# The softmax sums of a chunked learning-attention kernel: from a VectorE reduction to accumulator outputs of ScalarE's exponentials

## The chip, the cores and the metric

The kernel runs on the 8 cores of one Trainium2 chip. Each core takes one of the 8 batch rows and does the same program on it; the cores exchange nothing. The metric is the device time of one execution in microseconds (us), that of the slowest core. Smaller is better.

## What is computed

For every batch row of 1024 tokens with 128 features: a layer norm, then the sum of the input, an attention whose weights are learned as it goes, and a routed feed-forward of 8 experts. The attention has 16 heads. It walks over chunks of 64 tokens, and each chunk changes the two 64x64 matrices of every head:

```python
def step(carry, xs):
    W_in, W_out = carry
    qi, ki, vi, li, lo, wi, wo = xs
    p_q = jax.nn.softmax(jnp.einsum('bnhd,bDhd->bnhD', qi, W_in), axis=1)
    o = jnp.einsum('bnhD,bDhd->bnhd', p_q, W_out)
    p = jax.nn.softmax(jnp.einsum('bnhd,bDhd->bnhD', ki, W_in), axis=1)
    grad_out = jnp.einsum('bnhD,bnhd->bDhd', -p, vi)
    a = jnp.einsum('bDhd,bnhd->bnhD', W_out, vi)
    s = jnp.sum(p * a, axis=-1, keepdims=True)
    g_z = -(p * a - p * s)
    grad_in = jnp.einsum('bnhd,bnhD->bDhd', ki, g_z)
    W_in = wi[:, None, :, None] * W_in - li[:, None, :, None] * grad_in
    W_out = wo[:, None, :, None] * W_out - lo[:, None, :, None] * grad_out
    return ((W_in, W_out), o)
```

Both softmaxes go over the tokens of the chunk (axis 1 of b, n, h, D), so there is one sum for every head and every D, for queries and for keys.

## The kernel before

**Units and slots.** There are 16 chunks and 4 quads of heads (a quad is 4 heads), so 64 units, numbered `r`: chunk `r // 4`, quad `r % 4`. Every engine's program is a loop over 66 slots, and in slot `s` it does the softmax part of unit `s`, the first half of the learning of unit `s - 1` and the second half of unit `s - 2`. The feed-forward, the projections and the router fill the slots in between: pieces of them are named by slot in tables. The last unit of a quad's learning that somebody needs is number 59. Order on an engine is the order in which the program is written; between engines there are counting semaphores, written by hand.

**One unit through the engines.** With the names of the code and the lines of the kernel before:

1. TensorE multiplies the old output state by the output projection (`map_ps`) and makes the scores `z_ps`, both in PSUM (`b_zm` in the profile; lines 780 and 783, recorded as L607). It first waits for `exp_ready` and `map_ready` of the unit before, because it writes over the PSUM banks that ScalarE reads.
2. VectorE takes the negated maximum `nmax` (L1036): 4 values a partition, two heads' queries and two heads' keys.
3. ScalarE does four exponentials `exp_z(r, n)`, n = 0 to 3, of 128 partitions by 64 tokens each (L531), two, then the copy `p_tok` of the unit before (L560), then two more, then the copy `out_map` (L568) that raises `map_ready`. Behind these, in the same slot, come a tanh or a copy of the projections (L504 or L513) and the two relus of an expert's half (L525).
4. VectorE, in between, does the learning of the units before: `kv` (L1051), the two products with their row sums `pa_tok`, `s_tok` (L1058), the addition to the state (L1070), the two halves of `g_tok` (L1075). Then it sums the four exponentials, `esum` (L1080), and takes the reciprocals `erec` (L1084). Small steps of the layer norm, the rates and the router (`small_work(slot, place)`) stand between these, at place 1 between the sum and the reciprocal. Behind the reciprocal comes the silu of a projection (L988), if the slot has one.
5. GpSimd scales the state by its decay (L430) and then multiplies the exponentials by the reciprocals, `pz` (L439).
6. TensorE, in the next slot, transposes the keys' half of `pz` (L827) after the score products, the products for `a` and the two gradients (`b_ag`) and two transposes (L823, L824). In two slots of every eight it also multiplies `pz` with `out_map` (`attend`, `b_y`), ahead of these transposes. Then it goes on to projections (`b_proj`), one half of an expert's first matrix (`b_up`, in the last 15 slots in turn with `b_proj`), and one token tile of an expert's second matrix (`b_exp`).

The buffers `ez`, `esum` and `erec` have two places each, taken in turn by `r % 2`.

Of the kernel before, what the change touches and what calls it, by code (L numbers as in the profile page):

```python
# [7 lines left out]
ACT = mybir.ActivationFunctionType  # L8
AX = mybir.AxisListType
# [10 lines left out]
def build(nc, x, wqT, wkT, wvT, w1, w2, b2, front_pack, row_pack, state_pack, woT, out):  # L20
# [24 lines left out]
    with ctx:  # L45
# [6 lines left out]
        def sem(name):  # L52
            return ctx.enter_context(nc.semaphore(name))
# [65 lines left out]
        nmax = sb("nmax", [P, 2, 4])  # L119
        ez = sb("ez", [P, 2, 4, CHUNK])  # L120
        esum = sb("esum", [P, 2, 4])
# [18 lines left out]
        z_ps = b_zm[:, :, 0:2 * CHUNK].rearrange("p b (a n) -> p b a n", a=2)  # L140
# [55 lines left out]
        z_mm = sem("z_mm")  # L196
        max_ready = sem("max_ready")
        exp_ready = sem("exp_ready")
        esum_ready = sem("esum_ready")
        erec_ready = sem("erec_ready")  # L200
        p_ready = sem("p_ready")
        a_mm = sem("a_mm")
# [105 lines left out]
        def live(r):  # L308
            return 0 <= r < UNITS
# [142 lines left out]
        def _(eng):  # L452
# [75 lines left out]

            def exp_z(r, n):

                return eng.activation(ez[:, r % 2, n], z_ps[:, n % 2, n // 2], ACT.Exp, bias=nmax[:, r % 2, n:n + 1])  # L531

            for n in range(3):
                split_hi(n)
# [12 lines left out]
            for slot in range(SLOTS):  # L547
                if live(r := slot):

                    eng.wait_ge(max_ready, r + 1)  # L550
                    if r >= 2:
                        eng.wait_ge(p_ready, r - 1)
                    for n in range(2):
                        exp_z(r, n)
                if learns(r := slot - 1):

                    eng.wait_ge(pT_mm, r + 1)
                    if r >= 2:
                        eng.wait_ge(grad_mm, r - 1)
                    eng.activation(p_tok[:, r % 2], pT_ps.rearrange("p (h d) -> p h d", h=2), ACT.Copy).then_inc(p_tok_ready, 1)  # L560
                if live(r := slot):
                    exp_z(r, 2)
                    exp_z(r, 3).then_inc(exp_ready, 1)

                    if r >= 2 * QUADS:
                        eng.wait_ge(attn_mm, attended(r))
                    _, _, k, _, odd = unit_of(r)
                    eng.activation(out_map[:, odd, 2 * k:2 * k + 2], map_ps, ACT.Copy).then_inc(map_ready, 1)  # L568
                for g in range(GROUPS):
                    if slot == SPREAD_SLOT[g] + g:  # L570
                        copy_rates(g)
                for pair in first_pairs_at(slot)[:1]:
                    tanh_qk(0, pair)
                if slot in GATE_T_SLOT:
                    copy_gateT(GATE_T_SLOT.index(slot))
                if slot == 0:
                    tanh_rates(0)
                if slot < QUADS:
                    copy_first_v(slot)
                for pair in first_pairs_at(slot)[1:]:  # L580
                    tanh_qk(0, pair)
                if slot == 0:
                    split_hi(5)
                if at := proj_at(slot):
                    step, pair, is_v = at
                    if is_v:
                        copy_v(step, pair)
                    else:
                        tanh_qk(step, pair)
                for g in range(GROUPS):  # L590
                    if slot == EXP_SLOT[g]:
                        exp_router(g)
                if slot == T_SLOT:
                    hi_xnT(2)
                if slot == T_SLOT + 1:
                    copy_xnT(2)
                if slot == LOGITS_SLOT:
                    tanh_rates(1)
                for i in ups_at(slot):
                    relu(i)  # L600
                if 1 <= slot <= E:
                    split_hi(QKV_SPLITS + slot - 1)
# [267 lines left out]
        def _(eng):  # L870
# [142 lines left out]
            def small_work(slot, place):  # L1013
                at = slot, place
                if at in LN_AT:
                    layernorm(1, LN_AT[at])
                if at in RATE_AT:
                    rate_means(1, RATE_AT[at])
                for g in range(GROUPS):
                    if at in GATES_AT[g]:  # L1020
                        gates(g, GATES_AT[g][at])
# [10 lines left out]
            for slot in range(SLOTS):  # L1032
                if live(r := slot):

                    eng.wait_ge(z_mm, r + 1)
                    eng.tensor_reduce(nmax[:, r % 2].rearrange("p (a b) -> p b a", b=2), z_ps, AX.X, ALU.max, negate=True)\  # L1036
                        .then_inc(max_ready, 1)
                if slot * 2 + FIRST_PAIRS <= PAIRS:
                    silu(0, slot * 2 + FIRST_PAIRS - 1)
                small_work(slot, 0)  # L1040
                for i in ys_at(slot - 1)[-1:]:
                    add_expert(i)
                if learns(r := slot - 1):

                    step, c, k, _, _ = unit_of(r)
                    eng.wait_ge(kv_mm, r + 1)
                    if c == 0 and k == 0 and step % 2 == 0:
                        eng.wait_ge(rates_ready, step // 2 + 1)
                    if r >= 2:
                        eng.wait_ge(grad_mm, r - 1)  # L1050
                    eng.tensor_tensor(kv[:, r % 2].rearrange("p a s d -> p (a s) d"),  # L1051
                                      kv_ps.rearrange("p (a d) -> p a d", d=CHUNK),
                                      lr_s[:, k, :, step * SC + c].unsqueeze(2).broadcast_to([P, 4, CHUNK]),
                                      ALU.mult).then_inc(kv_ready, 1)

                    eng.wait_ge(p_tok_ready, r + 1)
                    for h in range(2):
                        op = eng.tensor_tensor_reduce(out=pa_tok[:, h], in0=a_ps[:, h], in1=p_tok[:, r % 2, h], scale=1.0,  # L1058
                                                      scalar=0.0, op0=ALU.mult, op1=ALU.add,
                                                      accum_out=s_tok[:, r % 2, h:h + 1])  # L1060
                    op.then_inc(s_ready, 1)
                if learns(r := slot - 2):

                    _, _, k, _, _ = unit_of(r)
                    eng.wait_ge(grad_mm, r + 1)
                    eng.wait_ge(decayed, r + 1)
                    if learns(r + 1):
                        eng.wait_ge(p_tok_ready, r + 2)
                    blocks = states[:, :, 2 * k:2 * k + 2]
                    eng.tensor_tensor(blocks, blocks, grad_ps.rearrange("p h i d -> p i h d"), ALU.add).then_inc(state_ready, 1)  # L1070
                if learns(r := slot - 1):

                    eng.wait_ge(s_ready, r + 1)
                    for h in range(2):
                        op = eng.scalar_tensor_tensor(g_tok[:, r % 2, h], a_ps[:, h], s_tok[:, r % 2, h:h + 1],  # L1075
                                                      p_tok[:, r % 2, h], ALU.subtract, ALU.mult)
                    op.then_inc(g_ready, 1)
                if live(r := slot):
                    eng.wait_ge(exp_ready, r + 1)
                    eng.tensor_reduce(esum[:, r % 2], ez[:, r % 2], AX.X, ALU.add).then_inc(esum_ready, 1)  # L1080
                small_work(slot, 1)
                if live(r := slot):
                    eng.wait_ge(esum_ready, r + 1)
                    eng.reciprocal(erec[:, r % 2], esum[:, r % 2]).then_inc(erec_ready, 1)  # L1084
                for pair in first_pairs_at(slot)[:1]:
                    silu(0, pair)
                small_work(slot, 2)
                if slot == 0:
                    for n in range(RATE_LINKS):
                        rate_means(0, n)  # L1090
                    bias_router(0)
                if (at := proj_at(slot)) and not at[2]:
                    silu(at[0], at[1])
                small_work(slot, 3)
                if slot == T_SLOT:
                    split_xnT(2)
                if slot == ROUTE_SLOT:
                    bias_router(1)
                if live(r := slot - 1) and r % (2 * QUADS) == 2 * QUADS - 1:
                    add_attention(r // (2 * QUADS), (ys_at(slot - 1) or [-1])[-1] + 1)  # L1100
                for i in ys_at(slot)[:-1]:
                    add_expert(i)
# [52 lines left out]
```

## Time and profile before

| what | us |
|---|---|
| median of 3 runs | 281.0 (280.98 to 281.87) |
| the profiled execution, its own time | 281.75 |
| its span, slowest core (core 5) | 279.7 |
| spans of the 8 cores | 276.3 to 279.7 |
| TensorE matmul busy | 263.2 (94%) |
| VectorE busy | 206.0 (74%) |
| ScalarE busy | 177.6 (63%) |
| GpSimd busy | 100.0 (36%) |

The profiled execution is one of the runs of this program. Its span is the time from the first to the last recorded instruction on the slowest core; 2.05 us lie around it. The mean clock granted to TensorE is 0.976 to 1.000 of full speed on the 8 cores. A busy share says how much of the span an engine had something in it; for TensorE it counts pipelined matmuls from start to end, so that short waits between them can hide in it. Idle time of an engine is told with what ended it: the instruction of another engine whose semaphore came last.

### The profile page before, as it was taken

To read this page: it belongs to the slowest core of one execution; us is meant where nothing else is said; L and a number is where in the kernel's file an instruction comes from. 1 tells how busy PE (TensorE), PEld (TensorE's weight loads), DVE (VectorE), ACT (ScalarE), POOL (GpSimd) and SP (SyncE) were. 2 spreads that over 40 slices of the span, in tenths; PEclk is the share of its full clock that TensorE was granted. 3 is DMA by queue.
4 is the path that set the end of the run, shared out by engine and by line. 5 is a ranking of instruction groups with operands and counts; after the bars stand their busy time and mean duration, and the time that the engine had idled before them with its cause. 6 is when DMAs were issued, how large, how long until landed. Compare 5 with 4: busy or idle time off the path is not lost.

```text
span 279.7 us, 10916 instructions; the slowest of 8 cores (276.3 to 279.7 us)
## 1 busy us (share of the span) xinstructions
PE 263.2 (94%) x4168; PEld 239.1 (85%) x4168; DVE 206.0 (74%) x850; ACT 177.6 (63%) x606; POOL 100.0 (36%) x152
## 2 busy tenths in 40 slices
PE   3789587999999999999999999999999999999996
PEld 2558576899999889999989989999999998989995
DVE  2644788869877988768789778778878788778642
ACT  2465767766775686556766666566656666566661
POOL 2432458555333232322344233223333234224200
PEclk9999999999999999999999999999999999999999
DMA  6998001300000000000000000000000000000000
GB/s 175 216 299 246 2 2 43 81 33 1 7 2 2 4 2 19 4 2 4 2 2 2 5 2 12 12 4 4 2 2 2 4 2 22 4 4 2 2 2 19
DMA packets 7874, 8.80 MB, mean 31 GB/s; under 512 B 2632, under 2 KB 4880, under 8 KB 7824
## 3 DMA queue, kind: packets, MB, share of 16 engines
q1 hardware_dynamic: 7600, 7.87, 10.6%
q8 instruction: 34, 0.56, 0.8%
q10 hardware_dynamic: 224, 0.24, 0.3%
q14 instruction: 16, 0.13, 0.2%
HBM read 7.59 MB, written 0.52 MB: 29 GB/s over the span
## 4 chain that ended last, share of the span: by engine, by line
PE 81%; DVE 6%; issue 4%; SPq 3%; DMA 3%; POOL 1%; ACT 1%; POOLq 0%; DVEq 0%
PE b_exp L607 20%; PE b_up L607 14%; PE b_zm L607 12%; PE b_proj L607 11%; PE b_y L607 8%; PE b_ag L607 6%; PE b_ag L823 5%; DMA wo_s<-in_woT 3%; PE b_ag L827 2%; PE b_ag L824 2%; SPq L361 2%; POOL pz L439 1%; SPq L351 1%; DVE g_tok L1075 1%; DVE nmax L1036 1%
## 5 line engine op out<-in xcount | busy, mean ns | idle before, releaser
L531 ACT ACTIVATE ez<-b_zm,nmax 128x64 f32<-128x64 f32 x256 | 66.8, 320 | 64.8 <-DVE nmax L1036 64.8
L439 POOL TENSOR_TENSOR pz<-ez,erec 128x256 f32<-128x256 f32 x64 | 39.5, 617 | 140.9 <-DVE erec L1084 140.9
L607 PE MATMUL b_exp<-w_s,hbuf 128*128 128x128 f32 x504 | 66.8, 275 | 0.0
L607 PEld LDWEIGHTS b_exp<-w_s,hbuf 128*128 128x128 f32 x504 | 61.6, 191 | 0.3 <-issue 0.2
L525 ACT ACTIVATE hbuf<-b_up,front_s 128x256 f32<-128x256 f32 x112 | 48.5, 501 | 1.4 <-PE b_up L607 1.3
L1036 DVE TENSOR_REDUCE nmax<-b_zm 128x4 f32<-128x256 f32 x64 | 27.1, 423 | 29.2 <-PE b_zm L607 29.0
L430 POOL TENSOR_TENSOR states<-states,rates 128x256 f32<-128x256 f32 x60 | 37.4, 624 | 14.5 <-PE b_ag L607 11.5
L1051 DVE TENSOR_TENSOR kv<-b_ag,rates 128x256 f32<-128x256 f32 x60 | 25.4, 424 | 18.2 <-PE b_ag L824 16.2
L607 PE MATMUL b_zm<-wo_s,states 64*64 64x128 f32 x512 | 29.0, 297 | 4.8 <-DVE qkT L988 3.4
L607 PE MATMUL b_up<-xnT_hi,w_hi 128*128 128x256 f32 x112 | 32.4, 290 | 0.0
L607 PE MATMUL b_up<-xnT_hi,w_lo 128*128 128x256 f32 x112 | 31.5, 281 | 0.0
L607 PE MATMUL b_up<-xnT_lo,w_hi 128*128 128x256 f32 x112 | 31.3, 279 | 0.0
L1075 DVE SCALAR_TENSOR_TENSOR g_tok<-b_ag,s_tok,p_tok 128x64 f32<-128x64 f32 x120 | 28.2, 276 | 0.0
L1080 DVE TENSOR_REDUCE esum<-ez 128x4 f32<-128x256 f32 x64 | 26.2, 409 | 2.3 <-ACT ez L531 2.3
L568 ACT ACTIVATE out_map<-b_zm 128x256 f32<-128x256 f32 x64 | 26.0, 406 | 0.0
L560 ACT ACTIVATE p_tok<-b_ag 128x128 f32<-128x128 f32 x60 | 16.7, 279 | 14.4 <-PE b_ag L827 14.4
L607 PE MATMUL b_zm<-qkT,states 64*64 64x128 f32 x512 | 25.8, 271 | 0.0
L1058 DVE CUSTOM_DVE_ANT_0 pa_tok<-b_ag,p_tok 128x64 f32<-128x64 f32 x120 | 22.2, 222 | 4.8 <-ACT p_tok L560 2.1
L1070 DVE TENSOR_TENSOR states<-states,b_ag 128x256 f32<-128x256 f32 x60 | 25.0, 416 | 0.1
L607 PEld LDWEIGHTS b_zm<-wo_s,states 64*64 64x64 f32 x512 | 13.5, 132 | 12.7 <-DVE qkT L988 3.8
L1003 DVE SCALAR_TENSOR_TENSOR res<-b_exp,gate,res 128x128 f32<-128x128 f32 x63 | 21.6, 343 | 2.9 <-PE b_exp L607 2.8
L607 PEld LDWEIGHTS b_up<-xnT_hi,w_hi 128*128 128x128 f32 x112 | 21.2, 189 | 1.3 <-issue 1.2
(152 smaller groups left out, 615.9 us busy)
## 6 DMA issues: line engine op xcount, KB each, us to landing
raw_ring<-in_w SPq DMA_DIRECT2D x6, 256.0 KB, 2.8
res<-in_x SPq DMA_DIRECT2D x2, 256.0 KB, 4.0
qkT<-in_wqT SPq DMA_DIRECT2D x2, 256.0 KB, 5.5
qkT<-in_wkT SPq DMA_DIRECT2D x2, 256.0 KB, 5.4
qkT<-in_wvT SPq DMA_DIRECT2D x2, 256.0 KB, 6.7
states<-in_state_pack SPq DMA_DIRECT2D x8, 64.0 KB, 5.4
wo_s<-in_woT SPq DMA_DIRECT2D x1, 512.0 KB, 7.4
qkT<-in_w SPq DMA_DIRECT2D x2, 256.0 KB, 8.0
```

The costliest lines, as they stand in the source:

```text
L430: eng.tensor_tensor(states[:, 0:2, bs], states[:, 0:2, bs], wd_s[:, :, bs, step * SC + c].unsqueeze(3).broadcast_to([P, 2, 2, CHUNK]), ALU ...
L439: eng.tensor_tensor(pz[:, r // QUADS % 2, r % QUADS], ez[:, r % 2], erec[:, r % 2].unsqueeze(2).broadcast_to([P, 4, CHUNK]), ALU.mult).the ...
L525: op = eng.activation(hbuf[:, e % 2, ft], up_bank(i)[:, n * TOK:(n + 1) * TOK], ACT.Relu, bias=b1_s[:, e * FT + ft:e * FT + ft + 1])
L531: return eng.activation(ez[:, r % 2, n], z_ps[:, n % 2, n // 2], ACT.Exp, bias=nmax[:, r % 2, n:n + 1])
L568: eng.activation(out_map[:, odd, 2 * k:2 * k + 2], map_ps, ACT.Copy).then_inc(map_ready, 1)
L607: return eng.matmul(o, a, b, start=start, stop=stop, **kw)
L1036: eng.tensor_reduce(nmax[:, r % 2].rearrange("p (a b) -> p b a", b=2), z_ps, AX.X, ALU.max, negate=True)\
L1051: eng.tensor_tensor(kv[:, r % 2].rearrange("p a s d -> p (a s) d"), kv_ps.rearrange("p (a d) -> p a d", d=CHUNK), lr_s[:, k, :, step * SC ...
L1058: op = eng.tensor_tensor_reduce(out=pa_tok[:, h], in0=a_ps[:, h], in1=p_tok[:, r % 2, h], scale=1.0, scalar=0.0, op0=ALU.mult, op1=ALU.add ...
L1070: eng.tensor_tensor(blocks, blocks, grad_ps.rearrange("p h i d -> p i h d"), ALU.add).then_inc(state_ready, 1)
L1075: op = eng.scalar_tensor_tensor(g_tok[:, r % 2, h], a_ps[:, h], s_tok[:, r % 2, h:h + 1], p_tok[:, r % 2, h], ALU.subtract, ALU.mult)
L1080: eng.tensor_reduce(esum[:, r % 2], ez[:, r % 2], AX.X, ALU.add).then_inc(esum_ready, 1)
```

## The change

Each of the four exponentials of a unit writes the sum of its results along the tokens to one column of `esum`, as the accumulator output of the instruction. VectorE's reduction `esum` and its semaphore `esum_ready` are gone; the reciprocal waits for `exp_ready` instead. The small steps of place 1 of a slot now stand ahead of the reciprocal and no longer behind the reduction. Since ScalarE now writes `esum`, which the reciprocal of two units before reads, its first exponential also waits for `erec_ready` of that unit.

```diff
-        esum_ready = sem("esum_ready")
...
-                return eng.activation(ez[:, r % 2, n], z_ps[:, n % 2, n // 2], ACT.Exp, bias=nmax[:, r % 2, n:n + 1])
+                return eng.activation(ez[:, r % 2, n], z_ps[:, n % 2, n // 2], ACT.Exp, bias=nmax[:, r % 2, n:n + 1],
+                                      accum_out=esum[:, r % 2, n:n + 1])
...
                     if r >= 2:
                         eng.wait_ge(p_ready, r - 1)
+                        eng.wait_ge(erec_ready, r - 1)
                     for n in range(2):
                         exp_z(r, n)
...
                     op.then_inc(g_ready, 1)
+                small_work(slot, 1)
                 if live(r := slot):
                     eng.wait_ge(exp_ready, r + 1)
-                    eng.tensor_reduce(esum[:, r % 2], ez[:, r % 2], AX.X, ALU.add).then_inc(esum_ready, 1)
-                small_work(slot, 1)
-                if live(r := slot):
-                    eng.wait_ge(esum_ready, r + 1)
                     eng.reciprocal(erec[:, r % 2], esum[:, r % 2]).then_inc(erec_ready, 1)
```

VectorE's program has 64 instructions fewer. In slot 16 the last step of the second layer norm (`xn`, four instructions) stands at place 1. Before:

```order
248 L1070 TENSOR_TENSOR states<-states,b_ag 128x2x128 [waits p_tok_ready,decayed,grad_mm]
249 L1075 SCALAR_TENSOR_TENSOR g_tok<-b_ag,s_tok,p_tok 128x64 [waits s_ready]
250 L1075 SCALAR_TENSOR_TENSOR g_tok<-b_ag,s_tok,p_tok 128x64
251 L1080 TENSOR_REDUCE esum<-ez 128x4 [waits exp_ready]
252 L906 TENSOR_SCALAR xn<-res,mean,rstd 128x128 [waits ln_chain]
253 L906 TENSOR_SCALAR xn<-res,mean,rstd 128x128 x3
254 L1084 RECIPROCAL erec<-esum 128x4 [waits esum_ready]
```

The same place on VectorE in the changed kernel, whose lines are numbered one higher or two lower:

```order
232 L1071 TENSOR_TENSOR states<-states,b_ag 128x2x128 [waits p_tok_ready,decayed,grad_mm]
233 L1076 SCALAR_TENSOR_TENSOR g_tok<-b_ag,s_tok,p_tok 128x64 [waits s_ready]
234 L1076 SCALAR_TENSOR_TENSOR g_tok<-b_ag,s_tok,p_tok 128x64
235 L907 TENSOR_SCALAR xn<-res,mean,rstd 128x128 [waits ln_chain]
236 L907 TENSOR_SCALAR xn<-res,mean,rstd 128x128 x3
237 L1082 RECIPROCAL erec<-esum 128x4 [waits exp_ready]
```

The reduction is gone from between `g_tok` and the layer norm's step; the order of the rest is the same. On ScalarE, in slot 52 (the first in which an expert's half lies in the bank `b_proj`), before:

```order
453 L531 ACTIVATE ez<-b_zm,nmax 128x64 [waits p_ready,max_ready]
454 L531 ACTIVATE ez<-b_zm,nmax 128x64
455 L560 ACTIVATE p_tok<-b_ag 128x128 [waits grad_mm,pT_mm]
456 L531 ACTIVATE ez<-b_zm,nmax 128x64 x2
457 L568 ACTIVATE out_map<-b_zm 128x256 [waits attn_mm]
458 L525 ACTIVATE hbuf<-b_proj,front_s 128x256 [waits y_mm,up_mm]
```

And in the changed kernel:

```order
453 L530 ACTIVATE ez,esum<-b_zm,nmax 128x64 [waits erec_ready,p_ready,max_ready]
454 L530 ACTIVATE ez,esum<-b_zm,nmax 128x64
455 L561 ACTIVATE p_tok<-b_ag 128x128 [waits grad_mm,pT_mm]
456 L530 ACTIVATE ez,esum<-b_zm,nmax 128x64 x2
457 L569 ACTIVATE out_map<-b_zm 128x256 [waits attn_mm]
458 L524 ACTIVATE hbuf<-b_proj,front_s 128x256 [waits y_mm,up_mm]
```

No instruction moves there; the four exponentials get a second output, and the first of them a third semaphore.

## Rows read from the trace of the kernel before

**Rows 1.** The page: busy us of each engine, share of the span, instructions.
```profile
PE 263.2 (94%) x4168; PEld 239.1 (85%) x4168; DVE 206.0 (74%) x850; ACT 177.6 (63%) x606; POOL 100.0 (36%) x152
```

**Rows 2.** Waits of TensorE from 20 us on: releaser, us in total, times, longest.
```profile
PE b_zm L607 <- DVE qkT L988: 3.4, 2, 1.9
PE b_y L607 <- issue: 1.2, 1, 1.2
PE b_ag L827 <- POOL pz L439: 1.0, 3, 0.4
PE b_y L607 <- POOL pz L439: 0.9, 3, 0.4
PE b_zm L607 <- DVE states L1070: 0.4, 1, 0.4
```

**Rows 3.** Groups by line: busy us, mean ns of one | idle before, releaser.
```profile
L531 ACT ACTIVATE ez<-b_zm,nmax 128x64 f32<-128x64 f32 x256 | 66.8, 320 | 64.8 <-DVE nmax L1036 64.8
...
L1080 DVE TENSOR_REDUCE esum<-ez 128x4 f32<-128x256 f32 x64 | 26.2, 409 | 2.3 <-ACT ez L531 2.3
...
L1058 DVE DVE_READ_ACCUMULATOR2_ANT s_tok<- 128x1 f32 x120 | 10.0, 83 | 0.0
```

**Rows 4.** Timeline of ScalarE, slots 29, 52 and 60: start, us, instruction.
```profile
143.46 0.41 ACT L568 ACTIVATE out_map<-b_zm 128x256 f32<-128x256 f32 x1
...
231.10 0.52 ACT L531 ACTIVATE ez<-b_zm,nmax 128x64 f32<-128x64 f32 x2 [0.92 <-DVE nmax L1036]
231.54 0.28 ACT L560 ACTIVATE p_tok<-b_ag 128x128 f32<-128x128 f32 x1
231.72 0.52 ACT L531 ACTIVATE ez<-b_zm,nmax 128x64 f32<-128x64 f32 x2
232.11 0.40 ACT L568 ACTIVATE out_map<-b_zm 128x256 f32<-128x256 f32 x1
...
259.67 0.40 ACT L568 ACTIVATE out_map<-b_zm 128x256 f32<-128x256 f32 x1
```

**Rows 5.** Timeline of TensorE, slots 30, 52, 53 and 61.
```profile
144.55 0.45 PE L607 MATMUL b_zm<-wo_s,states 64*64 64x128 f32 x8
...
229.90 0.45 PE L607 MATMUL b_zm<-wo_s,states 64*64 64x128 f32 x8
...
231.18 0.33 PE L827 MATMUL b_ag<-front_s,pz 128*128 128x128 f32 x1
...
233.04 0.45 PE L607 MATMUL b_zm<-wo_s,states 64*64 64x128 f32 x8
...
260.58 0.45 PE L607 MATMUL b_zm<-wo_s,states 64*64 64x128 f32 x8
```

**Rows 6.** Timeline of VectorE in slot 52.
```profile
231.85 0.22 DVE L1058 CUSTOM_DVE_ANT_0 pa_tok<-b_ag,p_tok 128x64 f32<-128x64 f32 x1
...
232.00 0.22 DVE L1058 CUSTOM_DVE_ANT_0 pa_tok<-b_ag,p_tok 128x64 f32<-128x64 f32 x1
...
232.87 0.41 DVE L1080 TENSOR_REDUCE esum<-ez 128x4 f32<-128x256 f32 x1
233.31 0.18 DVE L1084 RECIPROCAL erec<-esum 128x4 f32<-128x4 f32 x1
```

**Rows 7.** Timeline of GpSimd: slot 5's `pz` and slot 52's.
```profile
48.27 0.62 POOL L439 TENSOR_TENSOR pz<-ez,erec 128x256 f32<-128x256 f32 x1
...
233.57 0.61 POOL L439 TENSOR_TENSOR pz<-ez,erec 128x256 f32<-128x256 f32 x1 [1.86 <-DVE erec L1084]
```

**Rows 8.** Timeline of TensorE: the four waits for `pz` behind 60 us.
```profile
93.77 0.33 PE L827 MATMUL b_ag<-front_s,pz 128*128 128x128 f32 x1 [0.36 <-POOL pz L439]
...
145.80 1.09 PE L607 MATMUL b_y<-out_map,pz 128*64 128x128 f32 x16 [0.24 <-POOL pz L439]
...
237.54 1.09 PE L607 MATMUL b_y<-out_map,pz 128*64 128x128 f32 x16 [0.44 <-POOL pz L439]
...
244.95 1.09 PE L607 MATMUL b_y<-out_map,pz 128*64 128x128 f32 x16 [0.23 <-POOL pz L439]
```

## The prediction

> **What bounds the kernel now.** I read the page first, then the waits of TensorE, then one slot on every engine. The page gives TensorE as busy for 263.2 us, 94% of the span [rows 1]. Busy time alone could hide waits, so the second view is the list of what TensorE waited for from 20 us on: 6.9 us in all, ten times [rows 2]. The third is the timeline of a slot: in slot 52 the score products start at 229.90, those of slot 53 at 233.04, and the matmuls between them follow one another without a hole [rows 5]. So TensorE sets the pace, and another engine is worth only what TensorE waits for it. What the change takes from VectorE is large, 64 reductions, 26.2 us busy [rows 3], but VectorE is 74% busy and waits for TensorE in most slots.
>
> The waits in question are of two kinds. Three times the transpose of `pz` and three times the product with `out_map` wait for GpSimd's `pz`, 1.9 us together [rows 2]; four of the six lie behind 60 us, with 0.36, 0.24, 0.44 and 0.23 us of idle time [rows 8]. The rest is in the first slots, where VectorE is behind: two waits for a silu (3.4 us), one for a state (0.4), and the 1.2 us put down to "issue", which is a wait for `pz` too: GpSimd's `pz` of slot 5 runs from 48.27 to 48.89 [rows 7] and that product comes right behind it.
>
> **The softmax chain of a slot.** The path to `pz` in slot 52: the exponentials end at 231.72 + 0.52 = 232.24 [rows 4]. VectorE gets to the sum only at 232.87, since `g_tok` is in front of it, and the reciprocal starts at 233.31 [rows 6]. GpSimd starts `pz` at 233.57 [rows 7]. The sum is thus not held up by the exponentials but by VectorE's own queue, and its stretch is 233.31 - 232.87 = 0.44 us, handover included.
>
> **Removed: the reduction.** The reciprocal can stand where the reduction stood: 0.44 us earlier. Nothing is late next on the exponentials' side as long as they end, reads included, before VectorE is free, and here 0.63 us lie between.
>
> **Added: the accumulator reads on ScalarE.** No row of ScalarE shows an accumulator output. The nearest row in kind is VectorE's: its own accumulator output is recorded as a second instruction of 83 ns [rows 3]. I expect the same on ScalarE, one read behind each exponential. From below: on VectorE the read costs no time in the queue, since the two products, 0.22 us each, start 0.15 us apart although a read lies between them [rows 6]; so 0 per exponential is possible. Below 0 I exclude: the exponential keeps its elements and its operands. From above: two exponentials of 320 ns each [rows 3] take 0.52 together [rows 4], so one starts 0.20 us behind the other and they overlap by 0.12. A read that lets nothing overlap costs 0.12 + 0.08 = 0.20. I take 0.083, the duration of the nearest row laid on the queue whole, as ScalarE has no row to show that it hides: 4 x 0.083 = 0.33 us a slot, 21 us over 64 slots. ScalarE has the room as a whole: it idles 64.8 us ahead of the first exponentials [rows 3], about 1 us a slot.
>
> On the path these reads fall in two places:
>
> 1. `p_tok` stands behind the first pair. It ends at 231.54 + 0.28 = 231.82, and VectorE's products start at 231.85 [rows 4, 6], so two reads move VectorE's whole queue of the slot by 0.17. The reciprocal then gains 0.44 - 0.17 = 0.27 us. Where TensorE does a product with `out_map` in the slot, `p_tok` waits for TensorE anyway, the two reads are covered, and the gain is 0.44.
> 2. `out_map` stands behind all four. It ends at 232.11 + 0.40 = 232.51 [rows 4], and TensorE may not start the next scores before that. They start at 233.04 [rows 5]: 0.53 us between. A handover takes about 0.08 (reciprocal's end 233.49 to `pz` at 233.57 [rows 6, 7]). So 0.45 us of reads is free here. Slots 51 to 60 are the ten tight ones, since they carry no projection: 0.46 to 0.54 us between, the last of them 260.07 to 260.58 [rows 4, 5]. The room is 0.38 to 0.46, and 0.33 fits. In all other slots the distance is larger, the smallest in slot 29: 143.87 to 144.55, 0.68 us [rows 4, 5]. The two relus behind `out_map` come 0.33 later; the next half of the expert in the same bank waits for them, and wherever it must wait there is more than twice that to spare.
>
> **Moved.** The small steps of place 1 stay where they were between `g_tok` and the reciprocal; only the reduction ahead of them goes. That costs nothing. In slot 16 the reciprocal stands behind four instructions of the layer norm, as before, and comes 0.44 earlier. **The new wait** for `erec_ready` costs nothing: it is for the reciprocal of two slots before, and the wait for `p_ready` beside it is for the GpSimd product that followed that reciprocal. Behind it are queued this slot's exponentials, and VectorE would wait for them, but it is fulfilled a slot earlier. GpSimd and the DMA queues keep their instructions.
>
> **The sum.** Behind 60 us: the wait at 93.77 (slot 16, with a product with `out_map`) had 0.36 idle and a little more hidden in the pipeline; a `pz` 0.44 earlier gives back about 0.4. The waits at 145.80, 237.54 and 244.95 follow plain slots and get a `pz` 0.27 earlier, of 0.24, 0.44 and 0.23: 0.24 + 0.27 + 0.23 = 0.7. Together 1.1, say 1.2 with the hidden part. In the first slots the path goes through VectorE in slots 1 to 4. Each could gain 0.27, 1.1 in all. But ScalarE has tanhs, copies of the rates and high halves of weights queued behind the exponentials there, 0.33 later, and a silu, `kv` or a GpSimd split waits for some of them; I let about half of it go and take 0.5, with 0.1 and 1.2 as bounds. Slots 5 and on only pass this on. The end behind 260 us is TensorE's alone. In all 1.2 + 0.5 = 1.7 us: the span of 279.7 becomes 278.0 and the profiled execution's 281.75 becomes 280.05. The median of the runs is 0.75 below that execution; so 281.0 - 1.7 = 279.3.
>
> **The rivals.**
>
> - **Reads nearly free**, as in VectorE's queue. Then every slot gains 0.44: behind 60 us 0.4 + 0.24 + 0.44 + 0.23, some 1.4, and at the start up to 1.2: 278.4. For it speaks VectorE's own row; against it, that ScalarE's queue need not be built alike.
> - **Slower: ScalarE becomes the path of the late slots.** A read costs 0.20, so four cost 0.80 where 0.38 to 0.46 are free. In the eight of the ten late slots whose `p_tok` does not wait, the next scores wait for `out_map`, some 0.4 us each: +3.2. About ten slots of the middle, which have some 0.7 us of room, lose 0.1 each: +1.0. The reciprocal gains 0.44 - 0.40, so only slot 16's 0.4 and 0.1 at the start are left: 281.0 + 3.7 = 284.7. It decides from about 0.14 a read, where gain and loss are level. For it speaks that a read must come after the last sum is made, which two overlapping instructions may not allow; against it, VectorE's rows, where they overlap. The Trainium skill says in "ScalarE: Activation LUTs", section "What ACT_TABLE_LOAD costs", that back-to-back ACTIVATEs overlap by about 93 ns, and this trace shows 0.12 us; were that lost at every read, the page's figure would give 4 x (0.093 + 0.083) = 0.70 us a slot, an estimate, and a time slower than before as well. "VectorE: DVE Perf Modes", section "Two Vector instructions with no wait between them", counts an operation with an accumulator output as two instructions; this trace agrees, for VectorE, with its row of 83 ns.
> - **In between**: 0.11 to 0.15 a read. The late slots lose 0.05 to 0.2 us each and the gain shrinks: 280.2 to 281.3, around 280.8.
> - **The gain does not arrive**: TensorE's waits for `pz` end no earlier, because GpSimd's queue or a product in front of them takes the time, as in slot 5, where three router steps and a weight split precede `pz`. 281.0.
>
> **How the numbers follow.** Forecast (0.06 to 0.11 a read) 0.50, with 278.7 to 280.1; free reads 0.10; in between 0.13; gain does not arrive 0.09; slower 0.18. A measurement of this kernel can tell about 0.3%, 0.84 us, from no change: 280.16 and 281.84 are the bounds. Faster holds the first two: 0.60. Same holds most of the next two: 0.21. Slower 0.19. The likeliest time is 279.3. The range goes from 278.2, just under the free reads, to 282.3, which takes in the case in between and the mild part of the slower one, and leaves most of its 0.18 outside.
>
> **What would show it.** Right: a second ScalarE row at the exponentials' line, x256 and near 83 ns; a pair of exponentials that takes 0.6 to 0.7; reciprocals some 0.27 us nearer to the slot's scores in plain slots; no waits of TensorE for `pz` at slots 16, 30 and 56, and a third to a half of that at slot 54 left; slots 51 to 60 still about 3.06 to 3.14 apart. Wrong: waits of `b_zm` for `out_map` in the late slots, which means reads above 0.11; or exponentials of 0.32 that are as close as before, which means free reads; or waits for `pz` that stay although the reciprocals come earlier.

## The result and the profile after

The changed kernel takes 280.16 us, median of 22 runs, where the kernel before takes 282.36 us beside it, also in 22 runs. The ratio is 0.9926, 95% interval 0.9906 to 0.9947: 2.1 us of 282 less, between 1.5 and 2.6. The medians take in all runs; the ratio, here and below, leaves out the slow ones, in which the cores of a die show a lower granted clock (up to 316.5 us here). The forecast was 1.7 us less. The absolute 279.3 lies 0.9 below the measured median, since the kernel before came out at 282.4 in these runs and not at 281.0.

The page of the profile after, busy times by engine:

```profile
span 277.7 us, 11108 instructions; the slowest of 8 cores (274.6 to 277.7 us)
...
PE 261.0 (94%) x4168; PEld 237.6 (86%) x4168; DVE 181.3 (65%) x786; ACT 198.8 (72%) x862; POOL 100.6 (36%) x152
```

VectorE has lost 24.7 us of busy time and ScalarE has gained 21.2, against [rows 1]. TensorE has the same 4168 matmuls as before. The groups of ScalarE (busy us, mean ns | idle before, releaser), against [rows 3]:

```profile
L530 ACT ACTIVATE ez<-b_zm,nmax 128x64 f32<-128x64 f32 x256 | 78.7, 319 | 50.6 <-DVE nmax L1037 50.5
L530 ACT ACTIVATION_READ_ACCUMULATOR ez<-b_zm,nmax 128x1 f32 x256 | 53.6, 209 | 0.0
```

Each exponential is followed by a read of its own, 209 ns long, two and a half times VectorE's 83. What counts is the distance in the queue. ScalarE in slot 52 (start, us, instruction), against [rows 4]:

```profile
229.80 0.32 ACT L530 ACTIVATE ez<-b_zm,nmax 128x64 f32<-128x64 f32 x1 [0.60 <-DVE nmax L1037]
230.01 0.19 ACT L530 ACTIVATION_READ_ACCUMULATOR ez<-b_zm,nmax 128x1 f32 x1
230.10 0.31 ACT L530 ACTIVATE ez<-b_zm,nmax 128x64 f32<-128x64 f32 x1
...
230.39 0.28 ACT L561 ACTIVATE p_tok<-b_ag 128x128 f32<-128x128 f32 x1
...
231.12 0.41 ACT L569 ACTIVATE out_map<-b_zm 128x256 f32<-128x256 f32 x1
```

From the exponential to its read it is 0.21 us, from the read to the next exponential 0.09. Two exponentials were 0.20 apart before, now 0.30: a read takes 0.09 us of the queue, and the rest of its 0.21 us overlaps the neighbours. From the first exponential to `out_map` it was 232.11 - 231.10 = 1.01 us, now 1.32: four reads, 0.31 as these rounded rows show, 0.37 by the four steps of 0.09. (Most of the missing 0.06 is at `p_tok`, which before came 0.03 us late, when TensorE's transpose was done, and now doesn't wait.) VectorE, GpSimd and TensorE in the same slot, against [rows 5, 6, 7]:

```profile
231.32 0.47 DVE L1076 SCALAR_TENSOR_TENSOR g_tok<-b_ag,s_tok,p_tok 128x64 f32<-128x64 f32 x2
231.71 0.17 DVE L1082 RECIPROCAL erec<-esum 128x4 f32<-128x4 f32 x1
```

```profile
231.96 0.61 POOL L438 TENSOR_TENSOR pz<-ez,erec 128x256 f32<-128x256 f32 x1 [1.83 <-DVE erec L1082]
```

```profile
228.61 0.45 PE L608 MATMUL b_zm<-wo_s,states 64*64 64x128 f32 x8
...
231.67 0.45 PE L608 MATMUL b_zm<-wo_s,states 64*64 64x128 f32 x8
```

The slot's scores start at 228.61, so the reciprocal comes 3.10 us behind them; before it was 233.31 - 229.90 = 3.41. That is 0.31 earlier. The copy `out_map` ends at 231.12 + 0.41 = 231.53, and the next scores start 0.14 us later; before, 0.53 us lay between. In the changed kernel this distance is 0.14 to 0.15 us in all eight plain late slots (those of slots 51 to 60 without a product with `out_map`; these products are in slots 54 and 56), and so is it in slot 4 of either kernel. So 0.14 us is what the handover from `out_map` to the scores takes, and a distance of that size is a wait, also where the list of waits doesn't show one. TensorE's waits from 20 us on, against [rows 2]:

```profile
PE b_zm L608 <- DVE qkT L989: 3.0, 2, 1.7
PE b_y L608 <- issue: 1.0, 1, 1.0
PE b_zm L608 <- ACT out_map L569: 0.8, 1, 0.8
PE b_exp L608 <- issue: 0.2, 1, 0.2
```

The 1.9 us of waits for `pz` are gone from the list; the 1.0 us put down to "issue" is still slot 6's wait for `pz`, which ends at 46.83 + 0.62 = 47.45:

```profile
46.83 0.62 POOL L438 TENSOR_TENSOR pz<-ez,erec 128x256 f32<-128x256 f32 x1
```

```profile
41.85 0.45 PE L608 MATMUL b_zm<-wo_s,states 64*64 64x128 f32 x8 [0.81 <-ACT out_map L569]
...
47.55 1.09 PE L608 MATMUL b_y<-out_map,pz 128*64 128x128 f32 x16 [0.95 <-issue]
```

Two new ones stand in it, both behind ScalarE: a wait for `out_map` (slot 5's scores) and one before an expert's product, put down to "issue".

**Where the time went, by slots.** TensorE does a fixed amount of work in a slot, so the distance between the scores of two slots (the first of the eight `b_zm<-wo_s,states` matmuls) shows its waits one by one. The table gives the medians over the 8 cores of the profiled execution, in us. On every core the distance from slot 1 to slot 63 is 244.28 to 244.90 before and 242.97 to 243.17 after, far less scatter than the times have.

| distance | before | after | no sums | reads alone | half |
|---|---|---|---|---|---|
| slots 1 to 7 | 27.18 | 26.14 | 25.38 | 28.04 | 25.77 |
| 4 to 5 | 3.27 | 3.38 | 2.87 | 4.02 | 3.05 |
| 7 to 8 | 4.40 | 4.52 | 4.38 | 4.52 | 4.40 |
| 17 to 18 | 4.74 | 4.42 | 4.42 | 4.77 | 4.52 |
| 30 to 31 | 4.69 | 4.54 | 4.40 | 5.00 | 4.40 |
| 34 to 35 | 4.15 | 4.52 | 4.15 | 4.52 | 4.33 |
| 54 to 55 | 4.54 | 4.25 | 4.12 | 4.71 | 4.15 |
| 56 to 57 | 4.57 | 4.27 | 4.27 | 4.72 | 4.27 |
| 51 to 61, all ten | 33.68 | 33.06 | 32.60 | 34.57 | 32.63 |
| 1 to 63 | 244.65 | 243.08 | 241.16 | 248.12 | 241.88 |

(The last three columns are experiments, below.) Between before and after, slots 1 to 7 give 1.04 us, slot 17 gives 0.32, slot 30 0.15, slots 54 and 56 0.59 together. Slots 7 and 34 take back 0.12 and 0.37 and slot 28 0.09 (3.38 to 3.47), which no step of the prediction spoke of. The whole distance is 1.57 us shorter, at the lower end of the 1.5 to 2.6 of the times; the rest of the 2.1 lies outside these slots or in the scatter of the times, and isn't put down to anything here.

The 3.27 before in the row of slot 4 is the middle of two groups of cores: 3.00 to 3.02 us on cores 0, 1, 2 and 6, and 3.53 on cores 3, 4, 5 and 7, where VectorE's `prob` took 1.27 us and not 0.19 (the last section shows it). After, all eight take 3.37 to 3.44. So on the first four cores slot 4 became 0.37 longer, the price of four reads: its `out_map` had no room. On the other four it became some 0.15 shorter.

### The profile page after: what moved, and what is told of

The parts are those of the page before. It is cut to its first block, busy times and chain, and to the rows that moved or that the text cites. A ratio compares the mean times of both kernels' runs of the same rounds, so it can differ in the third digit from the quotient of the medians.

```text
span 277.7 us, 11108 instructions; the slowest of 8 cores (274.6 to 277.7 us)
## 1 busy us (share of the span) xinstructions
PE 261.0 (94%) x4168; PEld 237.6 (86%) x4168; DVE 181.3 (65%) x786; ACT 198.8 (72%) x862; POOL 100.6 (36%) x152
## 4 chain that ended last, share of the span: by engine, by line
PE 87%; ACT 3%; SPq 3%; DMA 3%; DVE 2%; issue 1%; DVEq 0%
PE b_exp L608 21%; PE b_up L608 15%; PE b_zm L608 14%; PE b_proj L608 11%; PE b_y L608 8%; PE b_ag L608 7%; PE b_ag L824 5%; DMA wo_s<-in_woT 3%; PE b_ag L828 2%; PE b_ag L825 2%; SPq L360 2%; ACT ez L530 2%; SPq L350 1%; DVE nmax L1037 0%; DVE qkT L989 0%
## 5 line engine op out<-in xcount | busy, mean ns | idle before, releaser
L530 ACT ACTIVATE ez<-b_zm,nmax 128x64 f32<-128x64 f32 x256 | 78.7, 319 | 50.6 <-DVE nmax L1037 50.5
L530 ACT ACTIVATION_READ_ACCUMULATOR ez<-b_zm,nmax 128x1 f32 x256 | 53.6, 209 | 0.0
L989 DVE SCALAR_TENSOR_TENSOR qkT<-tanh_s,b_proj 128x512 f32<-128x512 f32 x28 | 19.2, 685 | 4.7 <-ACT tanh_s L503 4.7
```

## The experiments

All ratios are to the kernel before, run beside it on the same chip.

**No sums at all.** What do the reads cost where VectorE has no sum to take?

```diff
-                return eng.activation(ez[:, r % 2, n], z_ps[:, n % 2, n // 2], ACT.Exp, bias=nmax[:, r % 2, n:n + 1],
-                                      accum_out=esum[:, r % 2, n:n + 1])
+                return eng.activation(ez[:, r % 2, n], z_ps[:, n % 2, n // 2], ACT.Exp, bias=nmax[:, r % 2, n:n + 1])
...
+            eng.memset(esum[:], 16.0).then_inc(esum_set, 1)
...
```

This kernel leaves the sums out and does not compute the function.

> The changed kernel without the accumulator outputs, and without any other sum: the reciprocal is taken of a constant, so the softmax is left without its sums. It shows what the sums cost in either place. Theory (VectorE's reduction was on the way to pz, and ScalarE's four reads now take their own room): compared with the changed kernel, the waits of TensorE behind the copies of the gates (slots 7 and 34, 0.13 + 0.37 us) go, the ten late slots lose their 0.04 us each, and the wait for out_map in slot 4 goes; about 1.2 us less than the changed kernel, 3 us less than the kernel before, ratio to before about 0.989. Rival 1 (the reads cost nothing, TensorE is the bound everywhere): the same time as the changed kernel, ratio 0.9926. Rival 2 (the gain comes from the order of VectorE's small steps): also the same as the changed kernel.

Measured: ratio 0.9869 (0.9820 to 0.9918); the distance is 241.16 us, 1.92 below the changed kernel's and 3.49 below the kernel before's. So the reads do cost, against both rivals, and more than the 1.2 I had expected. Most of the difference is in slots 1 to 7, 0.76 us, then the ten late slots with 0.46 and slot 34 with 0.37. By the times alone the two kernels can't be told apart, as the intervals of their ratios overlap. The late slots' scores in this run:

```profile
225.79 0.45 PE L608 MATMUL b_zm<-wo_s,states 64*64 64x128 f32 x8
...
228.82 0.45 PE L608 MATMUL b_zm<-wo_s,states 64*64 64x128 f32 x8
...
231.85 0.45 PE L608 MATMUL b_zm<-wo_s,states 64*64 64x128 f32 x8
```

They are 3.03 us apart, and this is TensorE's own work. The changed kernel has 3.06, which looked like the same figure as before but isn't TensorE's bound: before, 3.06 to 3.13 held small waits for `pz`, and after it holds small waits for `out_map`. Matmul by matmul, core 5 loses 0.11 us of slot 52 before the change at the transpose of `pz`, and after it 0.03 us right ahead of the next scores.

**The reads alone.** The added half of the change without the removed one.

```diff
...
-                return eng.activation(ez[:, r % 2, n], z_ps[:, n % 2, n // 2], ACT.Exp, bias=nmax[:, r % 2, n:n + 1])
+                return eng.activation(ez[:, r % 2, n], z_ps[:, n % 2, n // 2], ACT.Exp, bias=nmax[:, r % 2, n:n + 1],
+                                      accum_out=unused[:, r % 2, n:n + 1])
```

> The kernel before, with accumulator outputs written to a place that nobody reads; VectorE still reduces. It is the added half of the change alone. Theory: four reads of 0.09 us in the queue move the reciprocals of plain slots by 0.18 us. Eight of the late slots have only 0.06 to 0.08 us left before the transpose of pz and lose 0.1 us each; three products with out_map wait 0.18 us longer; the two gate copies cost 0.5 us; the first slots some 0.4 us. Together +2 to +2.5 us on the kernel before, ratio about 1.008. Rival (reads are covered, since ScalarE is idle for a third of the time): no change, ratio 1.000.

Measured: ratio 1.0189 (1.0147 to 1.0232), distance 248.12 us, 3.47 more than before. The reads are not covered by ScalarE's idle third. The size is beyond the 2 to 2.5 expected. The waits for `pz` grow where they were foreseen; slot 54's product:

```profile
242.56 1.09 PE L609 MATMUL b_y<-out_map,pz 128*64 128x128 f32 x16 [0.59 <-POOL pz L440]
```

0.59 us of idle time where it was 0.44 [rows 8]. Not foreseen were slot 4 (3.27 to 4.02 us) and the last slots, where the distance from slot 61 to 63 grows by 0.31. Slot 4's size is not that of the reads alone: on six cores `prob` takes 1.27 or 1.28 us and the slot 4.02, on the other two `prob` takes 0.19 and the slot 3.56 and 3.62, against 3.01 before on the cores with a short `prob`. In slots 61 and 62 VectorE has less or no learning in front of its sum and waits for the exponentials with their reads; its addition of an expert, which releases TensorE's bank, stands behind and ends at 269.52, and the expert's product starts at 269.57. This last link is read off the trace; no run took it apart.

With the two halves a table of four can be made, in us of the distance from slot 1 to slot 63:

| | VectorE sums | no sum on VectorE |
|---|---|---|
| no reads | 244.65 | 241.16 |
| four reads | 248.12 | 243.08 |

The reduction costs 3.5 us without the reads and 5.0 with them; the reads cost 3.5 with the reduction and 1.9 without. Both stand on one chain, exponentials to `pz`, and each has less room to hide in when the other is there. Of the 1.9, a good part is not on this chain but behind it on ScalarE: 0.37 and 0.14 at the gate copies of slots 34 and 7, and about 0.3 at `out_map` in the plain late slots. The change swaps one for the other: 3.49 us less and 1.92 more.

**The order of the small steps alone.** On the kernel before, `small_work(slot, 1)` ahead of the reduction.

```diff
+                small_work(slot, 1)
                 if live(r := slot):
                     eng.wait_ge(exp_ready, r + 1)
                     eng.tensor_reduce(esum[:, r % 2], ez[:, r % 2], AX.X, ALU.add).then_inc(esum_ready, 1)
-                small_work(slot, 1)
-                if live(r := slot):
```

> The kernel before, with VectorE's small steps of place 1 ahead of the reduction and no longer between it and the reciprocal: the part of the change that moves steps, alone. Theory (the order is worth nothing by itself): no change, ratio 1.000, the distance of slot 1's scores from slot 63's stays at 244.3 to 244.9 us. Rival (a part of the gain is the new order): up to 1.6 us less.

Measured: ratio 0.9997 (0.9962 to 1.0033), distance 245.01 us, 0.36 more than before. The order brings no part of the gain on a kernel that has the reduction. It costs a little. A possible reason is that the steps no longer fill the handover from the reduction to the reciprocal; no run was made on it.

**The gate copy first.** In slots 7 and 34 ScalarE copies the transposed gates out of the PSUM bank `b_exp`, and TensorE's next expert product writes to that bank. In the changed kernel, ScalarE and then TensorE in slot 34:

```profile
162.12 0.41 ACT L569 ACTIVATE out_map<-b_zm 128x256 f32<-128x256 f32 x1
162.39 0.57 ACT L485 ACTIVATE gateT<-b_exp 8x512 f32<-8x512 f32 x1
```

```profile
161.17 0.60 PE L654 MATMUL b_exp<-front_s,gate 128*8 128x128 f32 x4
...
163.06 1.13 PE L608 MATMUL b_exp<-w_s,hbuf 128*128 128x128 f32 x8 [0.24 <-issue]
```

The copy ends at 162.96 and the product starts at 163.06. The edit moves the copy ahead of `out_map`:

```diff
                     exp_z(r, 3).then_inc(exp_ready, 1)

+                    if slot in GATE_T_SLOT:
+                        copy_gateT(GATE_T_SLOT.index(slot))
                     if r >= 2 * QUADS:
                         eng.wait_ge(attn_mm, attended(r))
...
-                if slot in GATE_T_SLOT:
-                    copy_gateT(GATE_T_SLOT.index(slot))
```

> The changed kernel with the copy of the transposed gates on ScalarE (slots 7 and 34) put ahead of out_map. Theory (TensorE waits there because the gate copy stands behind four reads, in a PSUM bank that TensorE wants next): the distance from slot 34's scores to slot 35's falls from 4.52 us back to about 4.25, and slot 7's from 4.52 to 4.40; 0.4 us less in all, ratio to before about 0.991, and against the changed kernel too small to be sure of in the times, clear in the profile. Rival (those 0.5 us are something else, such as the gates' own chain on VectorE): both distances stay.

Measured: slot 34 takes 4.25 us and slot 7 4.40, both as expected; the distance is 242.80, 0.28 less than the changed kernel's, where 0.4 was expected; ratio 0.9922 (0.9895 to 0.9949). The wait is gone from the list, and so "issue" there was the gate copy behind four reads:

```profile
PE b_zm L608 <- DVE qkT L989: 3.0, 2, 1.7
PE b_y L608 <- issue: 1.0, 1, 1.0
PE b_zm L608 <- ACT out_map L571: 0.8, 1, 0.8
```

**A fifth read in the late slots.** This asks how much room four reads have left there.

```diff
...
-                    eng.activation(out_map[:, odd, 2 * k:2 * k + 2], map_ps, ACT.Copy).then_inc(map_ready, 1)
+                    eng.activation(out_map[:, odd, 2 * k:2 * k + 2], map_ps, ACT.Copy,
+                                   **({"accum_out": unused[:, r % 2:r % 2 + 1]} if slot >= 51 else {})).then_inc(map_ready, 1)
```

> The changed kernel with a fifth accumulator read, behind out_map, in slots 51 and on alone; nobody reads its result. Theory (the four reads have used up all the room of the late slots, TensorE now waits for out_map there by 0.04 us): the whole fifth read shows, 0.08 to 0.09 us in each of the eight plain late slots, whose distance grows from 3.06 to 3.15 us; +0.7 us on the changed kernel. Rival (room is left, TensorE's own work sets 3.06): distances stay at 3.06.

Measured: the plain late slots take 3.15 to 3.17 us, the ten of them together 33.75, 0.69 more than in the changed kernel. The ratio is 0.9974 (0.9937 to 1.0011). The scores of slots 51 to 53 in this run:

```profile
227.01 0.45 PE L610 MATMUL b_zm<-wo_s,states 64*64 64x128 f32 x8
...
230.17 0.45 PE L610 MATMUL b_zm<-wo_s,states 64*64 64x128 f32 x8
...
233.32 0.45 PE L610 MATMUL b_zm<-wo_s,states 64*64 64x128 f32 x8
```

A read of 0.09 us lengthens every plain late slot by 0.09: nothing of the room is left. Dearer reads would have shown here in full, as in the slower rival.

**The reciprocal first.** On the changed kernel, the reciprocal ahead of the small steps of place 1.

```diff
-                small_work(slot, 1)
                 if live(r := slot):
                     eng.wait_ge(exp_ready, r + 1)
                     eng.reciprocal(erec[:, r % 2], esum[:, r % 2]).then_inc(erec_ready, 1)
+                small_work(slot, 1)
```

> The changed kernel with the reciprocal ahead of the small steps of place 1. Theory (where such steps stand, in slots 3, 5, 16, 28 and some more, pz is not what TensorE still waits for, except 0.05 us in slot 17): within 0.2 us of the changed kernel's 243.1 us from slot 1's scores to slot 63's. Rival (the reciprocal still comes too late in the slots with small steps, slot 6's wait of 1.0 us for pz above all): that wait shrinks by the 0.7 us of the two reductions in slot 5, and the distance falls to about 242.4.

Measured: distance 243.69 us, 0.61 more than the changed kernel's, so both expectations missed; ratio 0.9964 (0.9926 to 1.0002). Slot 17 gains 0.26, but slot 29 takes 4.19 us for 3.75 and slot 4 3.65 for 3.38; slot 4 was not taken apart. VectorE, GpSimd and TensorE in this run, behind the exponentials of unit 28:

```profile
138.90 0.17 DVE L1081 RECIPROCAL erec<-esum 128x4 f32<-128x4 f32 x1
138.98 0.16 DVE L963 TENSOR_TENSOR prob<-gexp,grec 128x32 f32<-128x32 f32 x1
139.18 0.86 DVE L967 TENSOR_TENSOR gt<-prob 128x256 f32<-128x256 f32 x1
139.96 0.84 DVE L968 TENSOR_TENSOR eq<-prob 128x256 f32<-128x256 f32 x1
140.72 0.41 DVE L1037 TENSOR_REDUCE nmax<-b_zm 128x4 f32<-128x256 f32 x1
```

```profile
139.14 0.61 POOL L438 TENSOR_TENSOR pz<-ez,erec 128x256 f32<-128x256 f32 x1 [2.23 <-DVE erec L1081]
...
139.76 0.76 POOL L429 TENSOR_TENSOR states<-states,rates 128x256 f32<-128x256 f32 x1
```

```profile
143.04 0.45 PE L608 MATMUL b_zm<-wo_s,states 64*64 64x128 f32 x8 [0.38 <-ACT out_map L569]
```

The same place in the changed kernel:

```profile
139.48 0.43 DVE L967 TENSOR_TENSOR gt<-prob 128x256 f32<-128x256 f32 x1
139.82 0.83 DVE L968 TENSOR_TENSOR eq<-prob 128x256 f32<-128x256 f32 x1
```

```profile
139.62 0.76 POOL L438 TENSOR_TENSOR pz<-ez,erec 128x256 f32<-128x256 f32 x1 [2.34 <-DVE erec L1082]
```

With the reciprocal first, `pz` starts 0.04 us ahead of the comparison `gt`, and `gt` takes 0.86 us, on all eight cores. In the changed kernel `pz` starts 0.14 us behind it, and `gt` takes 0.43. The comparison `eq` is slow in both. The next maximum is late by the 0.43, and the scores of slot 30 wait 0.38 us for `out_map`.

**Half and half.** If reads are dear on ScalarE and a short reduction fits into a hole of VectorE, two of each might be best. The second pair keeps its accumulator outputs; VectorE sums the first pair between `kv` and the row products, where it waits for `p_tok`.

```diff
-                                      accum_out=esum[:, r % 2, n:n + 1])
+                                      **({"accum_out": esum[:, r % 2, n:n + 1]} if n >= 2 else {}))
...
-                    for n in range(2):
-                        exp_z(r, n)
+                    exp_z(r, 0)
+                    exp_z(r, 1).then_inc(pair_ready, 1)
...
+                if live(r := slot):
+                    eng.wait_ge(pair_ready, r + 1)
+                    eng.tensor_reduce(esum[:, r % 2, 0:2], ez[:, r % 2, 0:2], AX.X, ALU.add).then_inc(pair_summed, 1)
+                if learns(r := slot - 1):
                     eng.wait_ge(p_tok_ready, r + 1)
...
+                    eng.wait_ge(pair_summed, r + 1)
                     eng.reciprocal(erec[:, r % 2], esum[:, r % 2]).then_inc(erec_ready, 1)
```

> The changed kernel with accumulator outputs on the second pair of exponentials alone (two reads a slot); VectorE sums the first pair between kv and the row products, where it waits for p_tok. Theory (each read on ScalarE costs 0.09 us and delays out_map and the gate copy; a reduction of half the size costs VectorE about 0.2 us at a place where it has 0.1 to 0.2 us of idle time): late plain slots go from 3.06 back to 3.03, slot 34 from 4.52 to about 4.33, slot 7 to 4.40, slots 1 to 4 save about 0.4 us; VectorE's reciprocal stays where it is. Some 0.9 us less than the changed kernel, ratio to before about 0.989. Rival (the reduction on VectorE brings the waits for pz back): slots 54 and 56 go back towards 4.55 us and nothing is gained, ratio 0.993.

Measured: ratio 0.9888 (0.9836 to 0.9940), distance 241.88 us, 1.20 less than the changed kernel's, on all 8 cores between 241.68 and 242.16. The late plain slots are at 3.03, slot 34 at 4.33, slot 7 at 4.40, slots 54 and 56 stay short. VectorE in a late slot of this run:

```profile
228.05 0.42 DVE L1054 TENSOR_TENSOR kv<-b_ag,rates 128x256 f32<-128x256 f32 x1
228.39 0.27 DVE L1060 TENSOR_REDUCE esum<-ez 128x2 f32<-128x128 f32 x1
228.58 0.21 DVE L1064 CUSTOM_DVE_ANT_0 pa_tok<-b_ag,p_tok 128x64 f32<-128x64 f32 x1
```

The half reduction takes 0.19 us of the queue, and `p_tok` no longer carries two reads.

**Half and half, and the gate copy first.** Both edits at once.

> The same, with the gate copy ahead of out_map as well. Theory: slot 34 at 4.15 us, otherwise as the kernel with half of the reads; 1.1 us less than the changed kernel, ratio to before about 0.988. Rival: as above, only the gate copy's 0.3 us less than the changed kernel.

Measured: distance 241.60 us, 0.28 less again and 3.05 less than before; slot 34 is at 4.07, below even the kernel before's 4.15. The ratio is 0.9901 (0.9866 to 0.9935). By the distance this is the best of all versions that compute the sums, within 0.44 us of the one that takes none. By the times neither this version nor the one before it can be told from the changed kernel's 0.9926, as the intervals overlap.

## The prediction, step by step

- **What bounds the kernel: right, with a blind spot.** TensorE sets the pace, and every gain and loss that was traced was one of its waits. But its own work is 3.03 us a plain late slot, and the 3.14 of slot 52, which the prediction called free of holes, held 0.11 us of waiting at the transpose of `pz`.
- **The removed reduction: right in kind.** Without reads in the way it is worth 3.49 us; the rival with free reads, where every slot gains 0.44, had put that at 2.6. In the changed kernel the reciprocal moved 0.31 us in slot 52, forecast 0.27.
- **The price of a read: right in the queue, not in the record.** It takes 0.09 us, forecast as 0.083, and 0.37 a slot, forecast as 0.33. The row itself is 209 ns and not near 83. Neither the free reads nor the reads of 0.20 came true. The Trainium skill says in "ScalarE: Activation LUTs", section "What ACT_TABLE_LOAD costs", that ACTIVATEs back to back overlap by about 93 ns. In this trace an overlap of that size stands on either side of a read: 0.11 us between an exponential and its read, 0.10 between the read and the next exponential. So the estimate of 0.70 us a slot, for overlaps lost at every read, did not come true.
- **Room in the late slots: sized too large.** The step took 0.08 us for the handover from `out_map` to the scores, from another pair of engines; it is 0.14. So the room was some 0.33 us and not 0.38 to 0.46, the four reads of 0.37 overran it by 0.04, and the fifth showed in full.
- **The waits for `pz` behind 60 us: right in place, a little small.** Forecast 0.4 in slot 17 and 0.24, 0.27 and 0.23 in slots 30, 54 and 56; measured 0.32, 0.15, 0.29 and 0.30. That is 1.06 us of the 1.2.
- **The first slots: mis-sized.** The step gave 0.5 us to slots 1 to 4 and said that slots 5 and on only pass this on. From slot 1 to 5 the gain is 0.41 us (17.40 to 16.99), and slots 5 and 6 give 0.64 more: 0.41 and 0.23. Slot 6's is its wait for `pz`, named ahead of the sum and then left out of it. Of two further waits for `pz` in these slots, 0.43 in slot 4 and 0.20 in slot 5, both among the six of the prediction and both gone after the change, the sum took nothing either. The lines before the change:

```profile
40.95 0.33 PE L827 MATMUL b_ag<-front_s,pz 128*128 128x128 f32 x1 [0.43 <-POOL pz L439]
...
44.24 0.33 PE L827 MATMUL b_ag<-front_s,pz 128*128 128x128 f32 x1 [0.20 <-POOL pz L439]
```

- **The step that failed: what stands behind the exponentials on ScalarE.** The prediction followed `out_map`, the relus and, in the first slots, the tanhs there. It put the smallest distance from `out_map` to the next scores outside the late slots at 0.68 us, in slot 29, and the cost of the reads there at nothing. Three places were passed over. The gate copies of slots 7 and 34, whose PSUM bank TensorE wants back in the same slot, cost 0.12 + 0.37 us. In slot 4 the distance was 0.14 us already before the change, and the four reads show with 0.37 on the cores whose `prob` is short. In slot 28 the silu ahead of the maximum waits 0.77 us for a tanh that stands behind slot 27's reads, where it was 0.26, and `out_map` then is late for the scores: 0.09.
- **The total: in part luck.** Two errors of more than 0.5 us went opposite ways. The first slots gave 1.04 us where 0.5 was forecast, and the slots behind them 0.53 net where 1.2 was, and so the 1.7 came out near the 1.57 of the distance and the 2.1 of the times.
- **The order of the small steps: "costs nothing" was right.** In the change no step changes places; only the reduction ahead of them goes. The 0.36 us of the run on the order belong to a kernel that still has its reduction, and the reciprocal ahead of the steps was 0.61 us worse.

## What to carry to other kernels

An operation moved from one engine to another is worth the difference of two prices that depend on one another: measure the four corners (neither, each alone, both) and not only the swap. On the engine that receives it, go through every instruction queued behind, the rare ones of single slots too, and ask who waits for it and which buffer it holds. Where a slot's length stays the same after a change, one wait may have taken the other's place: a version without the work shows the bound itself. And look at the cores one by one before a median over them is explained: it can lie between two groups.

## What the runs showed of the hardware

- An accumulator output of a ScalarE activation is a second instruction, `ACTIVATION_READ_ACCUMULATOR`, 209 ns in the record for 128x1 and 0.09 us in the queue. VectorE's is 83 ns in the record and took no time in the queue [rows 3, 6].
- The handover from ScalarE's `out_map` to TensorE's scores, from the end of the one to the start of the other, is 0.14 to 0.15 us wherever TensorE waited for it; from VectorE's reciprocal to GpSimd's `pz` it was 0.08 [rows 6, 7].
- VectorE's `gt` with both operands in SBUF took 0.43 us where GpSimd's `pz` started 0.14 us behind it, and `pz` then took 0.76 for its usual 0.61. It took 0.86 us where `pz` had started 0.04 us ahead of it. Before the change, `prob` in slot 3 was the stronger case: 128x32 elements, 1.27 us, beside a GpSimd weight split that started 0.05 us ahead of it and ran to 36.88. VectorE and GpSimd on core 5:

```profile
35.66 1.27 DVE L962 TENSOR_TENSOR prob<-gexp,grec 128x32 f32<-128x32 f32 x1
36.85 0.41 DVE L1036 TENSOR_REDUCE nmax<-b_zm 128x4 f32<-128x256 f32 x1
```

```profile
35.61 1.27 POOL L402 TENSOR_TENSOR w_lo<-qkT,w_hi 128x512 fp32r<-128x512 f32 x1
```

The same on core 2 of the same execution, where the split started 0.86 us behind `prob`:

```profile
35.29 0.19 DVE L962 TENSOR_TENSOR prob<-gexp,grec 128x32 f32<-128x32 f32 x1
```

```profile
36.15 1.28 POOL L402 TENSOR_TENSOR w_lo<-qkT,w_hi 128x512 fp32r<-128x512 f32 x1 [0.87 <-ACT w_hi L459]
```

In the changed kernel, core 5:

```profile
35.00 0.19 DVE L963 TENSOR_TENSOR prob<-gexp,grec 128x32 f32<-128x32 f32 x1
```

```profile
35.24 1.28 POOL L401 TENSOR_TENSOR w_lo<-qkT,w_hi 128x512 fp32r<-128x512 f32 x1 [0.44 <-ACT w_hi L458]
```

On four cores of the kernel before (3, 4, 5 and 7), and on six of the run with the reads alone, VectorE's queue was held for a microsecond by a step that needs a fifth of one, and on exactly these cores slot 4 was 0.4 to 0.5 us longer than on the others. In the changed kernel `prob` takes 0.19 us on all eight. What sets the start of the split, at once behind `pz` on some cores and after a wait for ScalarE's `w_hi` on others, stays open.
